# Preparing a layer's weights inside the attention's first iterations, loading the alignment's distances at once, and a 128-row product for the row terms

### What does this kernel compute?

```python
B, S, D, F = 32, 256, 256, 1024      # 16 heads of 16
# layer 0
x = x + tanh(g_xattn[0]) * attention(layernorm(x), ctx, ctx, wq, wk, wv, wo)
def bitlinear(x, w):                 # ternary weights, one scale for each output row
    scale = max(mean(abs(w), axis=1, keepdims=True), 1e-5)
    return x @ (clip(round(w / scale), -1, 1) * scale).T
def ffn(x):
    h = bitlinear(x, w_fc) + gate * (x @ v.T @ fast_b.T @ u.T)
    r = maximum(h, 0)
    return bitlinear(r * r, w_proj)
x = x + tanh(g_ffn[0]) * ffn(layernorm(x))
# layer 1
def align(small, large):             # small = ctx, large = layernorm(x), for each batch
    dist = sqrt(max(sum(small**2)[:, None] + sum(large**2)[None] - 2 * small @ large.T, 0))
    cost = dynamic_time_warping(dist)          # row by row, min of up, left and diagonal
    i, j = backtrack(cost)
    return zeros_like(large).at[j].add(small[i])
x = x + tanh(g_xattn[1]) * align(ctx, layernorm(x))
x = x + tanh(g_ffn[1]) * int8_ternary_ffn(layernorm(x), w1, b1, w2, b2)
```

### What was edited?

`setup_weights` goes. Its loads are issued behind the loads of x in iterations -4 and -3; its work is put behind or inside iterations -2 and -1 of each engine, with semaphores of their own (`w_made`, `w_act`, `w_turned`, `pool_set`). The rounding and the copies out of PSUM move from VectorE to ScalarE, and the turned weights use banks that the softmax does not yet need. In the alignment, only the parts of three distance tiles that no load fills are cleared, by VectorE, and the loads start without a wait; ScalarE takes one root of a single element first, and ScalarE and VectorE wait for the constants a step later. `ones` and `hrows` have 128 rows in place of 64, of which the added ones are zeros in `hrows`.

```diff
-        ones = sb("ones", [32 * T, P], BF16)
+        ones = sb("ones", [P, P], BF16)
-        half, hpart, hrows = sb("half", [P, T]), sb("hpart", [P, 4, 32]), sb("hrows", [32 * T, S], BF16)
+        half, hpart, hrows = sb("half", [P, T]), sb("hpart", [P, 4, 32]), sb("hrows", [P, S], BF16)
-        setup_weights(nc, io, dict(wqT=wqT, wkT=wkT, wvT=wvT, woT=woT, wfcT=wfcT, wprT=wprT, gpr=gpr, fscl=fscl, low1=low1,
-                                   low2=low2, ident=ident,
-                                   ones=ones, hpart=hpart, hrows=hrows, gates=gates, vw=vw, qst=qst, kst=kst))
+        W_A, W_B, W_C = (bank[:].rearrange("p t s -> p (t s)") for bank in (oacc, s2[0], s2[1]))
@@ sync
+                if b.n < 2:
+                    sp.wait_ge(e["pool_set"], PADS_SET + b.n)
+            def weights_straight():
+                for n, tile in (("wk", wkT), ("wq", wqT), ("wv", wvT), ("wo", woT)):
+                    sp.dma_start(tile[:], io["L0_xattn_" + n + "_T"].rearrange("(c p) m -> p c m", p=P))\
+                        .then_inc(e["w_straight"], 16)
+
+            def weights_ffn():
+                sp.dma_start(wpr[:], io["L0_ffn_w_proj"].rearrange("(a p) f -> p a f", p=P)).then_inc(e["wpr_in"], 16)
+                sp.dma_start(vv[:], io["L0_ffn_v"]).then_inc(e["w_small"], 16)
+                sp.dma_start(fbT[:], io["L0_ffn_fast_b_T"]).then_inc(e["w_small"], 16)
+                sp.dma_start(u[:], io["L0_ffn_u"].rearrange("(f p) r -> p f r", p=P)).then_inc(e["w_small"], 16)
+                sp.dma_start(gin[:, 0:2], io["g_xattn"].partition_broadcast(P)).then_inc(e["w_small"], 16)
+                sp.dma_start(gin[:, 2:4], io["g_ffn"].partition_broadcast(P)).then_inc(e["w_small"], 16)
+                sp.dma_start(gin[:, 4:5], io["L0_ffn_gate"].partition_broadcast(P)).then_inc(e["w_small"], 16)
+                sp.dma_start(wfc[:], io["L0_ffn_w_fc"].rearrange("(a p) d -> p a d", p=P)).then_inc(e["wfc_in"], 16)
+            unrolled(iteration, {-4: weights_straight, -3: weights_ffn})
@@ tensor
+            def turn_proj(k):
+                pe.wait_ge(e["w_made"], PROJ_QUANT)
+                if k >= 2:
+                    pe.wait_ge(e["w_act"], COPIED + k - 1)
+                for j in range(2):
+                    f = 2 * k + j
+                    for a in range(C):
+                        last = pe.transpose((W_B, W_C)[k % 2][:, j * D + a * P:j * D + a * P + P],
+                                            wpr[:, a, f * P:f * P + P], ident[:])
+                last.then_inc(e["w_turned"], 1)
+                if at(b, 0):
+                    pe.wait_ge(e["pool_set"], IDENT_SET), pe.wait_ge(e["w_straight"], 64)
...
                 if there(s):
                     scores1(s, 0, 2)
+                if first:
+                    turn_proj(0), turn_proj(1)
                 if there(y):
                     proj(y, 0)
                 if there(s):
                     scores1(s, 2, 4)
+                if first:
+                    turn_proj(2), turn_proj(3)
...
+                if first:
+                    turn_fc(0, W_B, 3), turn_low(0, W_C, 4)
...
+            run(iteration, pe, {-2: low_factors})
@@ scalar
+            def round_weights():
+                act.wait_ge(e["w_made"], PROJ_SCALED)
+                for a in range(C):
+                    last = act.activation(wpr[:, a, :], wpr[:, a, :], ACT.Copy, bias=MAGIC, scale=rsc[:, FT + a:FT + a + 1])
+                last.then_inc(e["w_act"], 1)
+                act.wait_ge(e["w_made"], FC_SCALED)
+                for f in range(FT):
+                    last = act.activation(wfc[:, f, :], wfc[:, f, :], ACT.Copy, bias=MAGIC, scale=rsc[:, f:f + 1])
+                last.then_inc(e["w_act"], 1)
+                act.wait_ge(e["w_small"], 96)
+                act.activation(gates[:], gin[:, 0:4], ACT.Tanh).then_inc(e["w_act"], 1)
+                    put_proj(0), put_proj(1), put_proj(2), put_proj(3)
...
+                if first:
+                    put_fc(wfcT[:, 0, 0:512], W_B, 7)
+                    put_fc(low2[:, 0:512], W_C, 8)
+                    put_fc(wfcT[:, 0, 512:1024], W_B, 9)
+                    put_fc(low2[:, 512:1024], W_C, 10)
+                    put_fc(wfcT[:, 1, 0:512], W_B, 11)
+                    put_fc(wfcT[:, 1, 512:1024], W_C, 12)
+            unrolled(iteration, {-2: round_weights})
@@ vector
+            def row_scales(w_, cols, width):
+                nc_.link(v.tensor_reduce(scl[:, cols], w_[:], AX.X, ALU.add, apply_absolute_value=True))
+                nc_.link(v.tensor_scalar(scl[:, cols], scl[:, cols], 1.0 / width, 1e-5, ALU.mult, ALU.max))
+                nc_.link(v.reciprocal(rsc[:, cols], scl[:, cols]))
+                made()
+
+            def clamp(w_):
+                nc_.link(v.tensor_scalar(w_[:], w_[:], MAGIC, 1.0, ALU.subtract, ALU.min))
+                v.tensor_scalar(w_[:], w_[:], -1.0, None, ALU.max).then_inc(e["w_made"], 1)
+
+            def weights_first():
+                v.wait_ge(e["w_turned"], 1)
+                low = W_A[:, 0:C * RANK].rearrange("p (c r) -> p c r", r=RANK)
+                nc_.link(v.tensor_copy(fh[:], low))
+                nc_.link(v.tensor_tensor(fl[:], low, fh[:], ALU.subtract))
+                made()
+                v.wait_ge(e["wpr_in"], 16)
+                row_scales(wpr, slice(FT, FT + C), F)
+                for a in range(C):
+                    nc_.link(v.tensor_copy(sclb[:, a, :], scl[:, FT + a:FT + a + 1].broadcast_to((P, P))))
+                made()
+                v.wait_ge(e["wfc_in"], 16)
+                row_scales(wfc, slice(0, FT), D)
+                v.wait_ge(e["w_act"], PROJ_ROUNDED)
+                clamp(wpr)
+
+            def weights_second():
+                v.wait_ge(e["w_small"], 96)
+                nc_.link(v.tensor_tensor(u[:], u[:], rsc[:, 0:FT].unsqueeze(2).broadcast_to((P, FT, RANK)), ALU.mult))
+                nc_.link(v.tensor_scalar(u[:], u[:], gin[:, 4:5], None, ALU.mult))
+                nc_.link(v.tensor_copy(uh[:], u[:]))
+                nc_.link(v.tensor_tensor(ul[:], u[:], uh[:], ALU.subtract))
+                for half, part in enumerate((uh, ul)):
+                    nc_.link(v.tensor_copy(us[:, :, 64 * half:64 * half + 64].rearrange("p f (k r) -> p f k r", r=RANK),
+                                           part[:].unsqueeze(2).broadcast_to((P, FT, 4, RANK))))
+                v.wait_ge(e["w_act"], FC_ROUNDED)
+                clamp(wfc)
+
+            def weights_third():
+                blocks = low1[:].rearrange("p c (k a r) -> p c k a r", a=2, r=RANK)
+                nc_.link(v.tensor_copy(blocks[:, :, :, 0, :], fh[:].unsqueeze(2).broadcast_to((P, C, 4, RANK))))
+                nc_.link(v.tensor_copy(blocks[:, :, :, 1, :], fl[:].unsqueeze(2).broadcast_to((P, C, 4, RANK))))
+                nc_.link(v.tensor_copy(fscl[:], scl[:, 0:FT]))
+                v.wait_ge(e["w_act"], TANH_MADE), v.wait_ge(e["w_turned"], 6)
+                for t in range(T):
+                    nc_.link(v.tensor_scalar(gpr[:, t, :], W_A[:, 0:D], gates[:, 2:3], None, ALU.mult))
+                made()
...
                     maxima(s, 2, 4)
+                if at(i, -1):
+                    weights_second()
+            unrolled(iteration, {-2: weights_first, -1: weights_third})
@@ gpsimd
+            def pads(p):
+                w("q_parts", p + 1)
+                hc.link(pool.memset(qst[p][MAXROW:P, :, :].bitcast(F32), 0.0))
+                hc.link(pool.memset(kst[p][MAXROW:P, :, :].bitcast(F32), 0.0))
+                hc.link(pool.memset(kst[p][MAXROW:MAXROW + 2, :, :].bitcast(F32), BF16_ONES))
+                pool.sem_inc(e["pool_set"], 1)
...
+            unrolled(iteration, {-2: lambda: pads(0), -1: lambda: pads(1)})
@@ alignment
-            sp.wait_ge(zeroed, 1)
-            for r in range(ND):
-                pc.link(pool.memset(dist[r][:], 0.0))
-            pool.sem_inc(zeroed, 1)
             act.wait_ge(zeroed, 1)
-            act.wait_ge(consts, 1)
+            act.activation(dist[2][quad(3), 0, 0:1], dist[2][quad(3), 0, 0:1], ACT.Sqrt)
+            act.wait_ge(zeroed, 2)
             root(0)
             for s in range(NSTEP + 2):
+                if s == 1:
+                    act.wait_ge(consts, 1)
-            v.wait_ge(consts, 1)
+            v.memset(dist[2][quad(3), :, :], 0.0).then_inc(zeroed, 1)
+            ch.tick(v.memset(dist[0][quad(1), :, :], 0.0))
+            ch.tick(v.memset(dist[0][2 * NB:4 * NB, :, :], 0.0))
+            ch.link(v.memset(dist[1][2 * NB:4 * NB, :, :], 0.0))
+            v.sem_inc(zeroed, 1)
             for s in range(NSTEP):
+                if s == 1:
+                    v.wait_ge(consts, 1)
```

More of the change, by code:

```diff
@@ L43 @@
 MAXROW = DH * len(Q_PARTS)
+BF16_ONES = 1.0019378662109375
 ROWS = 8
@@ L155, in attention_phase @@
         ln_v, ln_y, powers = (sb(n, [P, 3 * T]) for n in ("ln_v", "ln_y", "ln_pow"))
```

(177 more changed lines are left out.)

### What did one profiled run look like?

How to read it: one execution, slowest core, us unless ns; L and a number is a source line. 1 busy time by engine, 2 the same in 40 slices (tenths; PEclk the granted TensorE clock), 3 DMA queues, 4 the chain that set the end, 5 groups by cost and what they waited for, 6 DMA issues and landing times. The chain is left out here.

```text
span 1886.1 us, 35769 instructions
## 1 busy us (share of the span) xinstructions
PE 1433.6 (76%) x10790; PEld 1074.4 (57%) x10821; DVE 1436.9 (76%) x4102; ACT 1097.6 (58%) x2374; POOL 558.5 (30%) x1002
## 2 busy tenths in 40 slices
PE   2689999999999999999999997233332002998986
PEld 1358788787887878778787765200000001666664
DVE  7467777777777777777777653499998998999996
ACT  0156676766767667666666754143334100999997
POOL 4112222322222223222322212300000001777885
PEclk9699999999999999999999998555555555999999
DMA  2444444444444444444434420222221001223221
GB/s 69 125 143 114 136 120 141 126 121 129 115 139 123 134 123 115 136 120 142 122 112 128 110 67 23 78 55 59 62 58 18 0 0 61 74 85 101 89 86 46
DMA packets 322936, 179.49 MB, mean 95 GB/s; under 512 B 93793, under 2 KB 318193, under 8 KB 322802
## 3 DMA queue, kind: packets, MB, share of 16 engines
q1 hardware_dynamic: 322802, 178.07, 33.5%
HBM read 122.91 MB, written 50.33 MB: 92 GB/s over the span
## 5 line engine op out<-in xcount | busy, mean ns | idle before, releaser
L807 DVE TENSOR_REDUCE nmax<-s 128x2 f32<-128x512 f32 x512 | 326.7, 680 | 11.8 <-PE s L380 10.7
L595 ACT ACTIVATE pt<-s 128x512 f32<-128x512 f32 x512 | 281.4, 612 | 70.0 <-PE s L395 70.0
L897 POOL TENSOR_TENSOR r<-rl 128x512 f32<-128x512 f32 x128 | 133.2, 1041 | 344.7 <-ACT rl L625 301.8
L380 PE MATMUL s<-kst,qst 96*128 96x256 bf16 x1024 | 158.9, 275 | 11.8 <-DVE nmax L807 7.3
L395 PE MATMUL s<-qst,kst 128*128 128x256 bf16 x1024 | 157.3, 275 | 1.1 <-ACT pt L595 0.8
L1309 PE MATMUL gate<-diag,one 128*128 128x512 f16 x35 | 21.3, 607 | 176.2 <-DVE left L1396 176.2
L625 ACT ACTIVATE rl<-wb,fscl 128x256 f32<-128x256 f32 x256 | 108.0, 477 | 66.2 <-PE wb L477 66.2
L473 PE MATMUL wb<-x2l,wfcT 128*128 128x256 f32 x512 | 143.8, 302 | 0.5 <-ACT dd L647 0.5
L407 PE MATMUL oacc<-pt,vw 128*32 128x256 f32 x2048 | 137.8, 387 | 6.1 <-ACT pt L595 5.7
L776 DVE TENSOR_TENSOR r2l<-r,r2h 128x512 fp32r<-128x512 f32 x128 | 88.6, 692 | 66.6 <-POOL r L897 40.4
L344 PE MATMUL wb<-wprT,r2l 128*128 128x256 f32 x512 | 131.7, 295 | 6.8 <-DVE r2l L776 6.8
(11 more groups left out here) (266 smaller groups left out, 3972.7 us busy)
## 6 DMA issues: line engine op xcount, KB each, us to landing
kst<-k_parts_dram SPq DMA_DIRECT2D x384, 64.0 KB, 2.6
qst<-q_parts_dram SPq DMA_DIRECT2D x384, 64.0 KB, 2.5
k_parts_dram<-kp SPq DMA_DIRECT2D x32, 384.0 KB, 5.1
q_parts_dram<-qp SPq DMA_DIRECT2D x32, 384.0 KB, 3.1
xin<-in_x_dram SPq DMA_DIRECT2D x32, 256.0 KB, 2.8
cT<-in_ctx_T_dram SPq DMA_DIRECT2D x32, 256.0 KB, 2.6
xres<-in_x_dram SPq DMA_DIRECT2D x32, 256.0 KB, 3.1
cin<-in_ctx_dram SPq DMA_DIRECT2D x32, 256.0 KB, 4.4
```

The source lines that it names most:

```text
L380: last = pe.matmul(s1[h % 2][:, t, :], qst[b.p][0:MAXROW, h, t * P:t * P + P], kst[b.p][0:MAXROW, h, :], start=True, stop=True)
L595: act.activation(pt[h % (2 * HPG)][:], s2[h % 2][:], ACT.Exp).then_inc(e["expd"], 1)
L807: v.tensor_reduce(nmax[:, T * h:T * h + T], s1[h % 2][:], AX.X, ALU.max, negate=True)\
L897: pool.tensor_tensor(r2[:], rl[:, k % 2], rl[:, k % 2], ALU.mult)\
```

### How fast was the old version?

| | us |
|---|---|
| median of three runs | 1886.23 (1884.69 to 1887.2) |
| the profiled execution | 1887.86, its span 1886.1 |
| TensorE busy in the span | 1433.6 (76%) |
| VectorE busy | 1436.9 (76%) |
| setup, row sums of both weights on VectorE (L1080) | 2.35 + 2.71 |
| setup, their scaling and rounding (L1085) | 1.95 + 2.19 |
| setup, their clamps (L1088, L1094), first weight | 4.55 + 4.56 |
| setup, their clamps, second weight | 1.71 + 1.71 |
| setup, u's products, parts and copies (L1011 to L1016) | 0.29 + 0.29 + 0.23 + 0.29 + 0.43 + 0.43 |
| setup, scaled gate rows (L1043) | 1.00 |

### What did the forecast say?

Two latency chains were taken to bound the time where the change acts: weight preparation before the first batch and the handover from attention to alignment. 1886 - 35 (start) - 5 (handover) - 2 (row terms) = 1844 us, range 1832 to 1857.

### Faster or slower?

Run time went down by 3.0%.

The changed kernel took 1828.37 us (1827.42 to 1829.93), beside 1886.23 us for the kernel before on the same chip: a ratio of 0.9695, 95% interval 0.9676 to 0.9714, which is 57.5 us less. That is faster, as forecast, but 4 us outside the fast end of the range and 16 us beyond the predicted time. One execution of the kernel before, at 2144.1 us, and one of the later kernel with 96 rows, at 7058.2 us, fell into a slow state and are left out of every median and ratio here. The ratios are formed from the single executions, so they can differ a little from the ratio of two medians.

A forecast was written before the change was run, and what follows sets the result against it.

The forecast's parts named there:

- The start: Weight preparation before the first batch: first key product near 9.5 us in place of 52.8, 43 us gained, net 35.
- the weight work: Moved between the first batches: charged 3 us after the first query product, 4 next iteration, 1 for FFN loads.
- The handover: From attention to alignment: loads starting at once, table loaded meanwhile, first row near 1203.8 in place of 1208.81, 5 us gained.
- The row terms: 64-row product in each attention batch: at most 6 us from 128 rows; 2 counted, as the type change may cause it.
- The rival: Unrolled attention: moved tiles or the 128-row product stall TensorE, 1.4 us in each of 32 batches, giving 1889; slower 0.03.

### Why was the prediction right in direction and wrong in size?

Of the 57.5 us gained, 43.6 come from the early start (the first transpose at 7.70 us in place of 52.11) and the handover, for which 40 were forecast: the changed kernel with only its row-term product put back to 64 rows took 1841.9 us in place of 1828.4, and its ratio to the old kernel is 0.9769. The rest, some 14 us, comes from the row-term product. It is also the main cause of the miss. It is the small bf16 product that adds the row terms of the distance between fp32 products. The prediction gave it 2 us. With this product alone raised from 64 to 128 rows the old kernel took 1872.7 us in place of 1884.5 (ratio 0.9925, interval 0.9908 to 0.9941: 14 us, between 11 and 17). Without this term the prediction would have been 1846 us, 4 us from the 1841.9 of the kernel without this part of the change.

- **The start.** The prediction put the first transpose near 8 us and the first key product near 9.5; they came at 7.70 and 9.10. It charged 8 us for the weight work put between the first batches, and the traces show 5.7 (44.4 us of lead at the first transpose, 38.7 at the end of the first batch's maxima). Right in mechanism, 3.7 us too low in gain: 35 forecast, 38.7 measured. Up to the first maxima the weight work cost the 4 us that it was charged (4.3). Of the 4 us charged from there to the end of the first batch's maxima 1.4 was paid: VectorE had 4.4 us of moved work there and not the 7 counted (u's products 1.95, two passes of the clamp at 1.23 and not 1.71, and the scaling of the gate rows only behind this point, at 51.47), of which 3.0 filled waits, as forecast.
- **The handover.** 5 us forecast, 4.95 measured: the loads are issued at once, and the table of ScalarE is loaded while they land. One link was not foreseen: the first root waited last for VectorE's clears, which ended at 1147.59. The one load that it needs was issued at 1144.63 and the ten loads took 2.0 us in the median to land, so by an estimate from these two numbers it was there at 1146.6, and the clears cost the last 1 us before the root.
- **The row terms, the step that failed.** Their gain was read from one gap alone, the 0.21 us from the 64-row product to what follows, "about twice" a bf16 product, which bounded the gain at 6 us; of that only 2 were counted, because a change of type might have caused it. Both halves were wrong. The change of type is not the cause: with 128 or with 96 rows this gap is 0.10 to 0.11 us with the same types. And the gap behind is only part: the load ahead of the product is laid bare as well, and the two groups of four fp32 products in the stretch took 0.96 and 1.06 us from start to start in place of 0.87. The four changes between 64 and 128 rows in a batch cost 0.59 us, 0.15 each on average; with two of them taken away by putting the 64-row products side by side the stretch shrank by 0.29. Net of 0.15 us lost again to a later wait, an iteration became 0.47 us shorter than 33.41, because TensorE is what paces it (busy for 33.2 of 33.4 us). In the two iterations that empty the pipeline 3.4 us more were gained, and TensorE's clock has a part in them. From the split of the last batch's maxima to the last row-term product the old kernel took 82.90 us at a mean granted clock of 0.82 of full speed, the changed one 79.50 us at 0.84, and the old one with 128 rows alone 80.09 us at 0.84. In the old kernel TensorE had been busy for 0.8 us from 1125.0 to 1127.5, then the clock fell, and over 1130.94 to 1132.64 it was 0.56, most of it at the lower level of 1.2 GHz; the four fp32 products there took 1.70 us in place of 0.96. At the same place of the changed kernel (1077.92 to 1079.76) the clock was 1.00. How much of the 3.4 us is due to the clock was not separated.
- **The rival.** The way to the other side, a disturbance of 1.4 us in every batch by moved tiles or by the 128-row product, did not occur. Its premise was the useful one: whatever changes in the repeated iteration counts 32 times. It pointed the other way.

The Trainium skill, "TensorEngine Tiling (Array Packing)", section "Tiling Modes", under "Key Properties", says that "Changing tiling mode (not just tile) drains the TensorE", and lists 64 rows as a row tiling of its own beside the full 128. The runs agree: a change between 64 and 128 rows costs 0.15 us on average, and 64 beside 64 costs nothing. By the runs 96 beside 128 costs nothing either. Read with the trace beforehand, this sentence would have named four changes in a batch in place of two gaps.

### What carries over to other kernels?

Where a small product stands between full ones on a TensorE that sets the pace, compare the whole stretch from start to start with what its parts take elsewhere, and look whether the weight load starts ahead of its product or with it. Zero rows that lift a product from 64 to 96 or 128 rows cost no time here (0.27 to 0.28 us a product with 64, 96 or 128) and let its load run early; if they can't be had, put the small products side by side, which returned half of the time in the stretch here, though only 2.7 us of the kernel's time. And price what repeats first: 0.47 us in an iteration was worth some 14 us, nearly three times the handover.

### What did the runs show that was not expected?

- VectorE and GpSimd still block each other in the moved work: two copies to `sclb` took 3.36 us beside GpSimd's clears of `kst` and 0.49 us in the old setup, where GpSimd had finished. The Trainium skill, "SBUF — State Buffer", section "Who interferes with whom", calls the port pair that the two share "an exclusive lock"; the trace agrees, since the copies ended at 24.28, 0.09 us after the clears, at 24.19. Behind these copies follow the row sums of the second weight (24.43), its rounding on ScalarE (27.25), the keys (31.70) and the first maxima (32.30), so up to 2.9 us (3.36 less 0.49) of the 4.3 lost ahead of the first maxima may be this block: an estimate from the rows, which no run tested.
- The same clamp of the first weight took 4.55 us a pass in the old setup, as two instructions beside such clears, and 1.23 us in the changed kernel as one instruction of 2048 columns with GpSimd idle. Moved under the attention it was cheaper, and in part hidden. The second weight's clamp took 1.71 us a pass as eight instructions in the old setup and 1.23 as one.
